# Third mixture of experts: up-products of unmasked tokens, down-products with tokens as rows, the choice applied as a column on VectorE

**Profiler page.** How to read it: one execution, slowest core, us unless ns; L and a number is a source line. 1 busy time by engine, 2 the same in 40 slices (tenths; PEclk the granted TensorE clock), 3 DMA queues, 4 the chain that set the end, 5 groups by cost and what they waited for, 6 DMA issues and landing times.

```text
span 359.7 us, 5653 instructions; the slowest of 8 cores (353.8 to 359.7 us)
## 1 busy us (share of the span) xinstructions
PE 303.9 (84%) x2100; PEld 182.0 (51%) x2102; DVE 211.0 (59%) x491; ACT 197.0 (55%) x417; POOL 127.3 (35%) x133
## 2 busy tenths in 40 slices
PE   1977878879999997889788796999977697899993
PEld 1744364544444434446536545888844585434441
DVE  2596844374768756655648842333336756349982
ACT  2220222726979971457339786787824992226452
POOL 3415274071000002066026832554511581206562
PEclk9975788799999999999679998999999755679998
DMA  7992000060355620000000000000000000000000
GB/s 164 317 331 98 1 0 1 2 232 2 110 190 184 223 111 2 0 3 2 3 0 2 0 3 0 0 2 0 4 2 0 2 2 2 0 2 0 0 4 29
DMA packets 3363, 18.24 MB, mean 51 GB/s; under 512 B 639, under 2 KB 895, under 8 KB 1799
## 3 DMA queue, kind: packets, MB, share of 16 engines
q1 hardware_dynamic: 3191, 17.63, 15.1%
q10 hardware_dynamic: 144, 0.25, 0.2%
HBM read 17.61 MB, written 0.26 MB: 50 GB/s over the span
## 4 chain that ended last, share of the span: by engine, by line
PE 59%; DVE 17%; ACT 12%; issue 5%; POOL 5%; DMA 2%; POOLq 0%; SPq 0%; ACTq 0%; DVEq 0%
PE PS L1759 8%; PE PS L1386 5%; PE PS L1388 5%; PE PS L1387 5%; PE PS L1382 4%; ACT MA L794 3%; DVE MA L1114 2%; PE PS L1749 2%; PE PS L1753 2%; PE PS L1750 2%; POOL MA L472 2%; DMA EAR<-in_early 2%; PE PS L1363 2%; PE PS L1872 2%; DVE AN L893 1%
## 5 line engine op out<-in xcount | busy, mean ns | idle before, releaser
L406 POOL TENSOR_TENSOR ARS<-AVE,EXPO 128x4 f32<-128x4 f32 x8 | 8.5, 1062 | 78.7 <-DVE AVE L887 78.7
L502 POOL TENSOR_TENSOR MA<-MA 120x1024 f16<-120x1024 f32 x12 | 26.2, 2189 | 26.4 <-ACT MA L698 26.4
L1759 PE MATMUL PS<-MA,W 128*128 128x512 f32 x64 | 32.3, 594 | 0.0
L1382 PE MATMUL PS<-SELX 128*128 128x512 f16 x86 | 27.3, 463 | 1.3 <-ACT SET L648 1.3
L550 POOL TENSOR_TENSOR MA<-MA 128x512 f16<-128x512 f32 x16 | 18.5, 1159 | 26.9 <-ACT MA L850 26.9
L721 ACT ACTIVATE MA<-PS,B1P 128x512 f32<-128x512 f32 x32 | 21.9, 685 | 6.5 <-PE PS L1753 3.3
L1114 DVE TENSOR_REDUCE MA<-PS 128x4 f32<-128x480 f32 x32 | 19.5, 652 | 9.4 <-PE PS L1615 9.4
L561 ACT ACTIVATE MA<-PS 128x512 f32<-128x512 f32 (+3 forms) x37 | 16.1, 455 | 12.9 <-PE PS L1598 7.0
L561 ACT ACTIVATE ANT<-PS 128x256 f32<-128x256 f32 (+2 forms) x15 | 6.4, 426 | 29.6 <-PE PS L1572 13.4
L692 ACT ACTIVATE MA<-PS 120x1024 f32<-120x1024 f32 x16 | 16.4, 1025 | 6.2 <-PE PS L1649 5.2
L1252 DVE SCALAR_TENSOR_TENSOR MA<-PS,BUS,MA 128x256 f32<-128x256 f32 x16 | 7.7, 484 | 19.2 <-ACT MA L771 19.2
(11 more groups left out here) (382 smaller groups left out, 910.8 us busy)
## 6 DMA issues: line engine op xcount, KB each, us to landing
AA<-in_split SPq DMA_DIRECT2D x9, 1024.0 KB, 4.8
W<-in_w SPq DMA_DIRECT2D x2, 2048.0 KB, 19.3
MA<-in_mid SPq DMA_DIRECT2D x1, 1216.0 KB, 12.2
SELX<-in_select SPq DMA_DIRECT2D x1, 512.0 KB, 16.7
ROW<-in_rows SPq DMA_DIRECT2D x1, 449.0 KB, 7.9
EAR<-in_early SPq DMA_DIRECT2D x1, 384.0 KB, 6.1
X<-in_x SPq DMA_DIRECT2D x1, 256.0 KB, 3.4
LAT<-in_late SPq DMA_DIRECT2D x1, 256.0 KB, 17.3
```

The costliest lines, as they stand in the source:

```text
L502: pool.tensor_tensor(ETL[u % 3][0:S2], ET[u % 2][0:S2], ETH[u % 3][0:S2], ALU.subtract).then_inc(sem["at_etl"], 1)
L1382: mm(bank(k), SELX[:, SEL_QH, 0, :], SELX[:, SEL_QH, :, :], start=True, stop=True)
L1759: mm(bank((4, 0)[(e - 1) % 2]), W2[:, e - 1, c, :], HID[:, c, :], start=(c == 0), stop=(c == 3)).then_inc(sem["m1_dn_ps"], 1)
```

**Starting point.**

| what | value |
|---|---|
| median of 3 runs | 359.62 us (358.95 to 361.95) |
| profiled execution: its own time; span of its slowest core (4) | 361.52 us; 359.7 us |
| busy over the span: PE, DVE, ACT, POOL | 84%, 59%, 55%, 35% |
| 310 to 320 us: granted TensorE clock | 0.50 |
| 320 to 350 us: granted TensorE clock | 0.99 to 1.00 |
| 320 to 350 us, in each 5 us: PE busy, DVE busy | 5.00 us, 3.37 to 4.90 us |
| tanh (L842), high part (L850), low part (L550), mean of one | 0.60, 0.63, 1.16 us |
| SG (L1341), HM (L1344), mean of one | 0.68, 0.69 us |
| mask matmuls (L1883), 8 of them, mean of one | 0.44 us |

**Task.**

```python
xn = _rms_norm(x, scale)
ids = jnp.argmin(_dist2(xn, centroids), axis=-1)
out = jnp.zeros_like(x)
for e in range(N_EXPERTS):
    h = jnp.einsum('bsd,dh->bsh', xn, up_w[e])
    a, g = jnp.split(h, 2, axis=-1)
    y = jnp.einsum('bsh,hd->bsd', a * jax.nn.silu(g), down_w[e])
    out = jnp.where((ids == e)[..., None], y, out)
return out + skip
```

**Modification.**

- The up-products take the unmasked tokens (MHS). The transposes of the choice, its copy, the mask matmuls and VectorE's masking are gone. ScalarE writes the f16 tokens before the squares, and the distances come on TensorE after the second step's up-matmuls; the small chain runs on VectorE after the second step, and ends with the choice times a constant, as a column for each block and expert.
- Down-products: the hidden values are now the stationary operand, 128 tokens at a time, and 128 weight columns move: 12 matmuls of 128 columns in place of 3 of 512 columns for each step, into one of two PSUM banks in turn, one expert at a time.
- After each expert VectorE adds bank times choice to X, four operations of 128x128. The final copy, transposes and addition are gone.
- Of the matmuls that only keep TensorE busy, 11 after the distances are dropped and 3 ahead of the first up-matmul are added.

```diff
 # TensorE
-    mask(e): mm(bank(e % 2), IDB[0:E3, e:e + 1].to_broadcast([E3, 128]), OHT[0:E3, :], start=True, stop=True)
-    thrice(bank(UPS[2 * n % 5]), WAS[:, e, :], 2 * F3, F3 + 128 * c, XM[e % 2], True, True)
-    thrice(bank(4), WBS[:, n // 2, :], F3, 128 * (n % 2), HMS[n % 4], n == 0, n == 2 * E3 - 1)
+    def gate(dst, e, at, first):
+        high, low = (WAS[:, e, 2 * F3 * l + at:2 * F3 * l + at + 128] for l in range(2))
+        mm(dst, high, MHS[:, 0, :], start=True, stop=False)
+        mm(dst, low, MHS[:, 0, :], start=False, stop=False)
+        if first:
+            after("xlo")
+        return mm(dst, high, MHS[:, 1, :], start=False, stop=True)
+    def down(n):
+        e, c = divmod(n, 2)
+        after("low", n + 1)
+        if c == 0 and e >= 2:
+            after("acc", e - 1)
+        high, low = (WBS[:, e, F3 * l + 128 * c:F3 * l + 128 * c + 128] for l in range(2))
+        for b in range(NB):
+            dst = bank(DNS[e % 2], N * b, N * b + N)
+            h, l = (HMS[n % 4][:, i, N * b:N * b + N] for i in range(2))
+            mm(dst, h, high, start=(c == 0 and b == 0), stop=False)
+            mm(dst, l, high, start=False, stop=False)
+            last = mm(dst, h, low, start=False, stop=(c == 1 and b == NB - 1))
+        last.then_inc(sem["m3_dn_ps"], 1)
+    warm(6, 3)
+    after("xpt", 2)
+    for n in range(2 * E3):
+        up(n)
+        if n == 1:
+            after("xpt", 3)
+            ...
+            last.then_inc(sem["m3_ds_ps"], 1)
+        if n >= M3LAG:
+            down(n - M3LAG)
+    for n in range(2 * E3 - M3LAG, 2 * E3):
+        down(n)
 # VectorE
-    dve.tensor_tensor(XM[e % 2], MHS, bank(e % 2).unsqueeze(1).to_broadcast([128, 2, T]), ALU.mult)
-    dve.tensor_tensor(x[:, :, :], bank4(5), x[:, :, :], ALU.add)
+    link(dve.tensor_scalar(SMALL[:, 4], SMALL[:, 3], 0.5 * WS ** -2, None, ALU.mult), 7)
+    def add(e):
+        after("dn_ps", 2 * e + 2)
+        if e == 0:
+            after("xx")
+        else:
+            after("acc", e)
+        for b in range(NB):
+            last = dve.scalar_tensor_tensor(x[:, b, :], bank(DNS[e % 2], N * b, N * b + N), SMALL[:, 4, b, e:e + 1],
+                                            x[:, b, :], ALU.mult, ALU.add)
+        last.then_inc(sem["m3_acc"], 1)
+    for n in range(2 * E3):
+        ...
+        if n == 1:
+            choose()
+        if n >= 5 and n % 2 == 1:
+            add((n - 5) // 2)
+    add(E3 - 2)
+    add(E3 - 1)
 # ScalarE
-    act.activation(YT3[:, :, :], bank4(4), ACT.Copy, scale=0.5 * WS ** -2).then_inc(sem["m3_yt"], 1)
```

More of the change, by code:

```diff
@@ L93 @@
     mx=8, turn_ps=2, less=7, nmt=2, l_ps=5, ctt=8, cm_ps=8, done=1)
-per("m3", xx=1, xpt=3, ds_ps=1, top=7, oh_ps=1, oht=1, mk_ps=E3, xm=E3, up_ps=2 * E3,
-    silu=2 * E3, sg=2 * E3, hm=2 * E3, high=2 * E3, low=2 * E3, dn_ps=2 * E3, yt=1, y_ps=1, out=1, stored=1)
+per("m3", xx=1, xpt=3, xlo=1, ds_ps=1, top=7, up_ps=2 * E3,
+    silu=2 * E3, sg=2 * E3, hm=2 * E3, high=2 * E3, low=2 * E3, dn_ps=2 * E3, acc=E3, stored=1)
 RUN = dict(a2=dict(at=0), a3=dict(at=1), m1=dict(mn=0, my=0), m2=dict(mn=1), m3=dict(mn=2, my=1))
@@ L134 @@
 M2N = M2E + 3 * (E2 + 3) + 2
-M3N = 11 + 4 * E3 + 2 * M3LAG + 1
 def turn(stage):
@@ L315, in build @@
         MHS = ma(0, 512).bitcast(F16).rearrange("p (a n) -> p a n", a=2)
-        XM = [ma(2048 + 512 * i, 512).bitcast(F16).rearrange("p (a n) -> p a n", a=2) for i in range(2)]
         SG = [ma(3072 + 512 * i, 512) for i in range(2)]
@@ L319, in build @@
         HMS = [ma(5120 + 512 * i, 512).bitcast(F16).rearrange("p (a n) -> p a n", a=2) for i in range(4)]
-        YT3 = aa(0, 512, NB, N)
         UPS = (5, 6, 7, 2, 3)
+        DNS = (4, 1)
         ET = [ma(1024 * i, 1024, HU, N) for i in range(2)]
@@ L540, in m3 @@
                 rstd(v, "mn")
[L541 to L550, removed]
+                pool.wait_ge(sem["my_xn"], v("my_xn", NB))
+                pool.tensor_tensor(X[:, :, :], X[:, :, :], AN[:, :, :], ALU.add).then_inc(sem["m3_xx"], 1)
+                for n in range(2 * E3):
+                    pool.wait_ge(sem["m3_high"], v("m3_high", n + 1))
+                    pool.tensor_tensor(HMS[n % 4][:, 1, :], HM[n % 2], HMS[n % 4][:, 0, :], ALU.subtract).then_inc(sem["m3_low"], 1)
             m1()
@@ new lines, in m3, with high @@
+                act.wait_ge(sem["mn_xh_ps"], v("mn_xh_ps", 1))
+                act.activation(MHT[:, :, :], bank4(1), ACT.Copy, scale=vec("scale3")).then_inc(sem["m3_xpt"], 1)
+                act.activation(MHS[:, 0, :], bank(1), ACT.Copy, scale=vec("scale3")).then_inc(sem["m3_xpt"], 1)
+                act.activation(SQT[:, :, :], bank4(1), ACT.Square, scale=vec("scale3")).then_inc(sem["m3_xpt"], 1)
+                def high(n):
+                    act.wait_ge(sem["m3_hm"], v("m3_hm", n + 1))
+                    if n >= 4:
+                        act.wait_ge(sem["m3_dn_ps"], v("m3_dn_ps", n - 3))
+                    act.activation(HMS[n % 4][:, 0, :], HM[n % 2], ACT.Copy).then_inc(sem["m3_high"], 1)
@@ L855, in _ @@
+                for n in range(2 * E3):
+                    act.wait_ge(sem["m3_up_ps"], v("m3_up_ps", n + 1))
+                    if n >= 2:
+                        act.wait_ge(sem["m3_hm"], v("m3_hm", n - 1))
+                    act.activation(SG[n % 2], bank(UPS[2 * n % 5]), ACT.Tanh, scale=0.5 / WS).then_inc(sem["m3_silu"], 1)
+                    if n:
+                        high(n - 1)
+                high(2 * E3 - 1)
             m1()
@@ L1310, in link @@
                     after("top", k)
-                for s in range(M3N):
+                for s in (0, 2):
                     head(s, v, x, 1e-6, None)
[L1313 to L1346, removed]
-                        after("xx")
-                        dve.tensor_tensor(x[:, :, :], bank4(5), x[:, :, :], ALU.add).then_inc(sem["m3_out"], 1)
@@ new lines, in m3, with choose @@
+                after("xpt", 2)
+                dve.tensor_tensor(MHS[:, 1, :], MHT[:, :, :].rearrange("p b n -> p (b n)"), MHS[:, 0, :],
+                                  ALU.subtract).then_inc(sem["m3_xlo"], 1)
+                def choose():
+                    after("ds_ps")
+                    link(dve.tensor_tensor(SMALL[:, 0], bank(0, 0, NB * E3).rearrange("p (b e) -> p b e", b=NB),
+                                           CSB[:, :].unsqueeze(1).to_broadcast([128, NB, E3]), ALU.add), 1)
+                    link(dve.tensor_reduce(SM4[:, 0, :], SMALL[:, 0], AX.X, ALU.min), 2)
+                    link(dve.tensor_tensor(SMALL[:, 1], SMALL[:, 0], SM4[:, 0, :].unsqueeze(2).to_broadcast([128, NB, E3]),
+                                           ALU.is_equal), 3)
+                    link(dve.tensor_tensor(SMALL[:, 2], SMALL[:, 1], RANK.unsqueeze(1).to_broadcast([128, NB, E3]),
+                                           ALU.mult), 4)
+                    link(dve.tensor_reduce(SM4[:, 1, :], SMALL[:, 2], AX.X, ALU.max), 5)
+                    link(dve.tensor_tensor(SMALL[:, 3], SMALL[:, 2], SM4[:, 1, :].unsqueeze(2).to_broadcast([128, NB, E3]),
+                                           ALU.is_equal), 6)
+                    link(dve.tensor_scalar(SMALL[:, 4], SMALL[:, 3], 0.5 * WS ** -2, None, ALU.mult), 7)
@@ new lines, in m3 @@
+                for n in range(2 * E3):
+                    after("silu", n + 1)
+                    if n >= 2:
+                        after("low", n - 1)
+                    dve.scalar_tensor_tensor(SG[n % 2], SG[n % 2], 1.0, bank(UPS[2 * n % 5]), ALU.add,
+                                             ALU.mult).then_inc(sem["m3_sg"], 1)
+                    after("sg", n + 1)
+                    dve.scalar_tensor_tensor(HM[n % 2], bank(UPS[(2 * n + 1) % 5]), 1.0 / WS, SG[n % 2], ALU.mult, ALU.mult).then_inc(sem["m3_hm"], 1)
+                    if n == 1:
+                        choose()
+                    if n >= 5 and n % 2 == 1:
+                        add((n - 5) // 2)
@@ L1877, in m3 @@
                 v = turn("m3")
-                OHT = CWT.bitcast(BF16)
                 def after(name, k=1):
                     pe.wait_ge(sem["m3_" + name], v("m3_" + name, k))
[L1881 to L1892, removed]
+                def gate(dst, e, at, first):
[5 more added lines that the diff above has]
+                    return mm(dst, high, MHS[:, 1, :], start=False, stop=True)
@@ new lines, in up @@
+                def up(n):
+                    e, c = divmod(n, 2)
+                    if n >= 3:
+                        after("hm", n - 2)
+                    gate(bank(UPS[2 * n % 5]), e, F3 + 128 * c, n == 0)
+                    if n >= 2:
+                        after("sg", n - 1)
+                    gate(bank(UPS[(2 * n + 1) % 5]), e, 128 * c, False).then_inc(sem["m3_up_ps"], 1)
+                def down(n):
+                    e, c = divmod(n, 2)
+                    after("low", n + 1)
[9 more added lines that the diff above has]
+                    last.then_inc(sem["m3_dn_ps"], 1)
```

(49 more changed lines are left out.)

**Estimate beforehand.** It took the routing chain ahead of the first up-product, then TensorE with VectorE nearly as busy, to bound the last stage. Minus 9.5, plus 1, plus 1, minus 0.9 made about minus 8.5: 351 us, range 348 to 355.5.

**After the run.** New time over old: 0.9732, so faster.

| | before | changed |
|---|---|---|
| median, us | 359.28 (358.01 to 361.95, 4 runs) | 350.67 (348.93 to 351.68, 4 runs) |
| ratio, 95% interval | | 0.9732, 0.9682 to 0.9781 |
| span of the slowest core of the profiled execution | 359.7 (core 4) | 347.1 (core 3) |

The kernel is 2.7% faster: 8.6 us between the medians, 9.6 us by the ratio (359.28 times 0.0268), with 7.9 to 11.4 us inside the interval.

A forecast was written before the change was run, and what follows sets the result against it.

The forecast's parts named there:

- The head: Start of the last stage: with routing off it, first SG at 311 us (full clock), 9 to 10 earlier; minus 9.5 in the sum.
- The body: First SG to last HM: VectorE, about 4.1 us for each expert, sets the pace; 31.5 us, 1 more than before.
- becomes the bound, slightly over TensorE: Body of the last stage: VectorE at about 4.1 us for each expert, TensorE at about 1.95 us a step.
- half clock in the first steps: First steps of the last stage: TensorE's clock still at half, 1 to 2 us more; plus 1 in the sum.
- The tail: End of last HM to last addition: from 4.85 us to about 4.0, so 0.9 us less.
- The way to the slower side: Last stage: 128-column matmuls with changing weights cost 0.11 us, not 0.054; whole 360 us or more; chance of slower 0.03.

**Why the prediction was right, and which of its terms were not.**

The main cause of the 9.6 us: the routing (distances, choice, transposes, copy, masks, masking) no longer stands between the tokens and the first up-product. The head, that is the stretch from ScalarE's activation of the tokens to the first SG (VectorE's first product, made after the first tanh), fell from 11.0 to 11.3 us on five of the eight cores (9.85 to 14.07 on the others) to 3.75 to 4.26. With that path alone put back into the changed kernel, the head was 9.92 to 11.33 us again, the whole last stage 44.35 us on the median core against 38.55, and the kernel took 358.27 us (ratio to before 0.9967, 0.991 to 1.0024).

Of the 7.2 us that the head lost, about 1.4 are TensorE's clock, which fell to half inside the old head on seven cores (3.4 us at half on most) and did not in the new one; with the path put back it fell again, on six.

With the path put back, 3.2 us of the stage's 9.0 stayed gained. Of these 1.95 are the body, from the first SG to the last HM (VectorE's last product of hidden values): 30.46 to 28.51 us, because six mask matmuls of 0.41 us left it. Another 0.9 are the tail from there to the last addition, 5.54 to 4.66 us, and the remaining 0.3 the spread between cores. In the changed kernel 1.4 us of the body are given back, since the distances now lie in it: 29.89.

The predicted 351 us was met, 350.67. That it was met so closely is luck: the head gained 2.3 us less than forecast and the body 2.6 us more, and the two errors cancel.

- **The head, predicted 9.5 us shorter, was about 7.2 shorter.** The mechanism was right and the time of the changed head nearly too: with its first SG forecast for 311 us at full clock, and the tokens' activation at 307.18 on the core that was read, it was put at 3.8 us, and took 3.75 on four cores and 4.26 on the other four. What was mis-sized is the old head. It was read from the one core that the page shows, the slowest, whose head took 14.07 us because its clock stood at half for 10.2 of it; the other seven took 9.85 to 12.41. Only the eight-core view shows what is typical, and the fall of the median stage, 9.0 us, fits the measured gain.
- **The body, predicted to grow by 1 us with VectorE as the bound, and by 1 more for a half clock, shrank by 0.57.** The failed step is "becomes the bound, slightly over TensorE". The estimate took 0.72 us for each of two SG and two HM and 1.1 for four additions, which add up to 3.98 and not to the stated 4.1 (unless the choice, 1.5 us once, is spread over the eight experts, which is not said). In the trace an expert costs VectorE 3.77 us without its waits: SG and HM start 0.70 to 0.72 apart, but the additions 0.61 after an HM, and the next operation 1.03 after the additions began, not their shown 1.1. TensorE takes 3.93 without a gap. With 18 of VectorE's 32 additions left out, the body stayed at 29.89. With a third of the down-products left out it fell to 28.6, so the two engines are near a tie, and an error of 0.2 to 0.3 us in an expert named the wrong one. The estimate also gave no size to what TensorE loses and gains: six masks of 0.41 us leave the body (2.5), the turned products add 0.3, and the 16 small distance matmuls, 0.11 us from start to start, add 1.7; that is 0.5 us less, against 0.57 measured.
- **No half clock in the first steps, for which 1 us was added.** The fear came from the same core's trace. Dense matmuls after a rest of 1.45 us kept the full clock even without the three filler matmuls; before, the rest of 1.45 us was followed by 16 matmuls of 8 columns, then by fillers and waits, and the clock fell within the head on seven of the eight cores.
- **The tail, predicted to go from 4.85 to 4.0 us (from the end of the last HM), went to 3.97**, along the forecast path: high part, low part, twelve short matmuls, four additions.
- **The way to the slower side did not come.** It asked for 0.11 us for each 128-column matmul with new weights; they took 0.056, a quarter of 0.22 and no more. The Trainium skill ("TensorE: Matmul & The Clock Gate", section "Wait — 56ns, not 53.3ns?") gives 55.6 ns for 128 and 215.7 ns for 512 columns at full clock; this trace agrees with both. The same page of the Trainium skill (section "LDWEIGHTS (loading the stationary operand)") has a formula, columns over 1.2, which gives an estimate of 107 ns for one load of 128 columns. The records show 98 ns for each, and matmuls with new weights start 0.056 us apart all the same, so here the loads overlap one another and a sum of their durations would have been wrong.

What stays open: the split of the body's change between masks, turned form and distances is read from the starts of the matmuls; none of them was run by itself. Nor does a run show why one core in eight of the kernel before kept its full clock through the same instructions.

**What to carry to other kernels.**

A selection that is applied at the input of a long product chain puts its whole latency ahead of the chain; applied at the output, as a column once rows are tokens, it can be made ready while the chain runs. Turning a product (512 columns moving once into 128 moving four times) cost 0.02 us a step here, in f16 at full clock, so the layout can be chosen by what follows. Take a stage's duration from all cores before it enters a sum: the slowest core of the profiled execution was here the one whose clock had stood at half longest, with 14.07 us for a stretch that took 11.0 to 11.3 on five others.

**What the runs showed of the hardware that was not expected.**

- The same instructions of one program on eight cores took 9.85 to 14.07 us, in the order of their time at half clock (0 us for 9.85, 3.4 to 3.5 for 11.01 to 11.26, 7.3 for 12.41, 10.2 for 14.07), while the TensorE-bound body agreed to 0.01 us on all eight at full clock.
- Filler matmuls in a rest did not hold the clock where thin work followed (11.2 us with them, 11.26 without), and were not needed where dense work followed (3.75 us without them, 3.75 to 4.26 with them). The Trainium skill ("TensorE: Matmul & The Clock Gate", section "What's actually happening") states that activity releases a throttle that is the default. The traces agree so far: on core 3 of the changed kernel the clock went from half to full at about 306.1 us, after fillers and transposes that had followed one another without a rest. But the work alone did not decide whether it fell: with the same thin work one core of eight kept 1.00 through its head, with and without the fillers. In the kernel before that was the core whose clock had risen 2.1 us ahead of the tokens' activation; on the others it rose between 0.7 us ahead of it and 0.5 us after. No run varies this by itself.
- Four VectorE operations of 128x128 f32 from PSUM with a column as factor: 0.34 us each as shown, but only 1.03 us for four, up to the start of the next.
- Why four heads of the changed kernel took 4.26 us and four 3.75 goes with an overlap of VectorE and GpSimd. On cores 1, 2, 4 and 5, whose clock was already full 2 us ahead of the stage, the tokens' activation started 0.7 us ahead of GpSimd's addition to X (L540) and not with it. So VectorE's low part of the tokens (L1299) began while that addition still ran for 0.65 us, and took 1.20 us. On the other four GpSimd ended at most 0.08 us after it began, and it took 0.69. Timeline of core 1:

```profile
303.98 1.27 POOL L540 TENSOR_TENSOR X<-X,AN 128x512 f32<-128x512 f32 x1 [1.28 <-DVE AN L878]
...
304.59 1.21 DVE L1299 TENSOR_TENSOR MA<-MHT,MA 128x512 f16<-128x512 f32 x1 [0.69 <-ACT MA L821]
```
